# Wide mask term, values and scores in halves, the order of the quads and of the loads changed, in a two-layer cross-attention kernel

## The diff under test

The mask term of a layer-two quad becomes one 512-column matmul for each bank, over 6 rows, in place of 32 small ones; its flags come from a key mask that is laid out on the host. Scores are made two banks at a time, each half after one exponent of the quad before, and the maxima wait for a half each. Values are split in halves too, with projections or output products between them. The layer-one quads move from places 3 and 4 (from 0) to 2 and 3. The projections of pair 1 of layer two move behind scores(1), and the second load of cn, the masks, xn, wo and part of lora_b are issued later, behind waits. The output products of pair 1's layer one move ahead of the last quad's values.

```diff
-QUADS = [("second", 0, 0), ("second", 0, 1), ("second", 1, 0), ("first", 0, 0), ("first", 1, 0), ("second", 1, 1)]
...
+QUADS = [("second", 0, 0), ("second", 0, 1), ("first", 0, 0), ("first", 1, 0), ("second", 1, 0), ("second", 1, 1)]
+TURNED = (1, 2, 4, 6, 7, 8)
+RM_DONE = (1, 2, 2, 2, 3, 4)
+OT_DONE = (1, 2, 4, 6, 7, 8)
...
+        key_mask_sb = sb("key_mask_sb", [P, FLAGS])
+        flags = sb("flags", [P, PAIRS, 2, P], BF16)
...
             sp.dma_start(cn_sb[:, 0, HALF:], cn[0:P, HALF:]).then_inc(ld_cn[1], 16)
-            load_mask(0)
-            sp.dma_start(cn_sb[:, 1], cn[P:2 * P]).then_inc(ld_cn[2], 16)
+            sp.dma_start(key_mask_sb[:], key_mask).then_inc(ld_keys, 16)
             sp.dma_start(cT_sb[:], cT).then_inc(ld_c, 16)
             sp.dma_start(wkv_sb[:], wkv).then_inc(ld_wkv, 16)
             sp.dma_start(lora_b_sb[:, 0:2 * P], lora_b[:, 0:2 * P]).then_inc(ld_b, 16)
             for half in range(2):
                 sp.dma_start(wq_sb[:, :, 2 * half:2 * half + 2], wq[:, :, 2 * half:2 * half + 2]).then_inc(ld_wq[half], 16)
             sp.dma_start(lora_b_sb[:, 2 * P:2 * P + H], lora_b[:, 2 * P:2 * P + H]).then_inc(ld_bq, 16)
-            load_mask(1)
             sp.dma_start(consts_sb[:], consts).then_inc(ld_consts, 16)
-            for j in range(PAIRS):
-                sp.dma_start(xn_sb[:, j], xn[j * P:(j + 1) * P]).then_inc(ld_xn, 16)
-            sp.dma_start(wo_sb[:], wo).then_inc(ld_wo, 16)
-            sp.dma_start(lora_b_sb[:, 2 * P + H:], lora_b[:, 2 * P + H:]).then_inc(ld_bo, 16)
+            sp.wait_ge(pe_st, 4)
+            sp.dma_start(cn_sb[:, 1], cn[P:2 * P]).then_inc(ld_cn[2], 16)
...
                                          .rearrange("p (r d) -> p r d", r=4)).then_inc(ld_v0, 16)
+            load_mask(0)
+            sp.wait_ge(pe_fold, 4)
+            load_mask(1)
+            for j in range(PAIRS):
+                sp.dma_start(xn_sb[:, j], xn[j * P:(j + 1) * P]).then_inc(ld_xn, 16)
+            sp.wait_ge(pe_st, 6)
+            sp.dma_start(lora_b_sb[:, 2 * P + H:], lora_b[:, 2 * P + H:]).then_inc(ld_bo, 16)
+            for half in range(2):
+                sp.dma_start(wo_sb[:, 2 * half:2 * half + 2], wo[:, 2 * half:2 * half + 2]).then_inc(ld_wo[half], 16)
 
             sp.wait_ge(dv_out, 1)
...
             def scores(q):
 
                 layer, j, cq = QUADS[q]
-                if q:
-                    pe.wait_ge(ac_ex, 2 * q)
                 if layer == "second":
                     pe.wait_ge(ac_k1, 1 if q == 0 else j + 2)
                     if q == 0:
                 else:
                     pe.wait_ge(ac_k0, 2)
                     pe.wait_ge(ac_q0, j + 1)
...
+                for half in range(2):
+                    if q:
+                        pe.wait_ge(ac_ex, 2 * q - 1 + half)
                     for khi in range(2):
-                        for r in range(GROUPS):
-                            rows = slice(r * QD, r * QD + PARTS)
+                        for r in (2 * half, 2 * half + 1):
+                            rows = slice(r * QD, (r + 1) * QD)
                             for c in range(4):
-                                keys = (cq * 4 + c) * CH + khi * QD
...
                                 last = mm(SC[c * QD:(c + 1) * QD, r * H + khi * HALF:r * H + (khi + 1) * HALF],
...
+                                          weights, moving, start=(khi == 0), stop=(layer == "first" and khi == 1),
+                                          skip_group_check=True)
+                    if layer == "second":
+                        if half == 0:
+                            pe.wait_ge(dv_flags, 1)
+                            pe.wait_ge(ld_few, 16)
+                        for r in (2 * half, 2 * half + 1):
+                            rows = slice(r * QD, r * QD + 2 * PARTS)
+                            last = mm(bank(r), flags[rows, j, cq],
+                                      neg_sb[rows].unsqueeze(2).to_broadcast([2 * PARTS, 2, 4, CH]), start=False,
+                                      stop=True, skip_group_check=True)
+                    last.then_inc(pe_st, 1)
...
+            def values(q, half):
 
                 layer, j, cq = QUADS[q]
-                if layer == "second":
-                    pe.wait_ge(ac_v1, 2 * j + 2)
-                else:
-                    pe.wait_ge(ld_v0, 16 * 8 * PAIRS)
-                for r in range(GROUPS):
-                    if r % 2 == 0:
-                        pe.wait_ge(ac_ex, 2 * q + r // 2 + 1)
+                if half == 0:
+                    if q:
+                        pe.wait_ge(dv_tr, TURNED[q - 1])
+                    if layer == "second":
+                        pe.wait_ge(ac_v1, 2 * j + 2)
+                    else:
+                        pe.wait_ge(ld_v0, 16 * 8 * PAIRS)
+                        pe.wait_ge(ld_consts, 16)
+                pe.wait_ge(ac_ex, 2 * q + half + 1)
+                for r in (2 * half, 2 * half + 1):
...
-            pe.wait_ge(ld_w1[0], 16)
+            pe.wait_ge(ld_w1, 16)
             pe.wait_ge(ld_cn[0], 16)
             project_q1(0, HALF, 0, SC[:, 0:HALF])
             project_k1(0, HALF, 0, SC[:, H:H + HALF])
             pe.wait_ge(ld_cn[1], 16)
             project_q1(HALF, H, 0, V[:, H:H + HALF])
             project_k1(HALF, H, 0, V[:, 0:HALF])
-            pe.wait_ge(ld_w1[1], 16)
             project_v1(0, TX)
             scores(0)
-            pe.wait_ge(ld_cn[2], 16)
-            pe.wait_ge(ac_k1, 2)
-            project_k1(0, H, 1, V[:, 0:H])
             pe.wait_ge(ac_v1, 2)
-            project_q1(0, H, 1, X[:])
-            pe.wait_ge(ac_qm, 4)
-            pe.wait_ge(ac_k1, 3)
-            project_v1(1, V)
             pe.wait_ge(ld_a, 16)
             pe.wait_ge(ld_c, 16)
             low_rank(0, T[:, 0:HALF], [cT_sb[:, k, :] for k in range(KT)])
+            project_k0()
             fold(0)
-            project_k0()
+            project_v0(0)
             scores(1)
-            pe.wait_ge(ac_v1, 4)
-            values(0)
-            pe.wait_ge(ac_qm, 8)
-            project_v0()
-            fold(1)
+            pe.wait_ge(ac_qm, 4)
+            values(0, 0)
+            project_v0(1)
+            values(0, 1)
             pe.wait_ge(ld_x, 16)
             pe.wait_ge(ac_k0, 2)
             low_rank(1, T[:, HALF:], [xT_sb[:, k, :] for k in range(KT)])
             pe.wait_ge(ac_v0, 2)
             pe.wait_ge(ld_wq[0], 16)
             project_q0(0, range(2))
-            scores(2)
-            pe.wait_ge(dv_tr, 1)
-            values(1)
+            fold(1)
             pe.wait_ge(ld_wq[1], 16)
             project_q0(0, range(2, 4))
             finish_q0(0)
-            fold(2)
+            scores(2)
+            values(1, 0)
+            pe.wait_ge(ld_cn[2], 16)
+            project_k1(0, H, 1, T[:, 0:H])
+            values(1, 1)
             pe.wait_ge(ac_q0, 1)
             project_q0(1, range(2))
-            scores(3)
-            pe.wait_ge(dv_tr, 2)
-            values(2)
+            fold(2)
+            pe.wait_ge(ac_k1, 3)
+            project_q1(0, H, 1, T[:, 0:H])
             project_q0(1, range(2, 4))
             finish_q0(1)
+            scores(3)
+            values(2, 0)
+            pe.wait_ge(ac_qm, 8)
+            pe.wait_ge(ac_q0, 2)
+            project_v1(1, TX)
+            values(2, 1)
             fold(3)
-            pe.wait_ge(ld_consts, 16)
+            pe.wait_ge(ac_v1, 4)
             mm(T[:, 0:1], w1bias_sb, b1v_sb, **ONE).then_inc(pe_bias, 1)
-            pe.wait_ge(ac_q0, 2)
+            pe.wait_ge(dv_on, 1)
+            outputs1(0, 0, opens=True)
             pe.wait_ge(dv_on, 2)
-            outputs1(0, 0, opens=True)
+            outputs1(0, 1)
             scores(4)
-            pe.wait_ge(dv_tr, 3)
-            values(3)
-            outputs1(0, 1)
+            values(3, 0)
+            pe.wait_ge(dv_on, 3)
+            pe.wait_ge(dv_beff, 1)
+            low_rank(2, T[:, 0:P], [o0[:, 0, r] for r in range(KT)])
+            pe.wait_ge(ld_wo[0], 16)
+            outputs0(0, range(1))
+            values(3, 1)
+            outputs0(0, range(1, 2))
             fold(4)
+            pe.wait_ge(ld_wo[1], 16)
+            outputs0(0, range(2, 4))
+            scores(5)
+            values(4, 0)
+            finish_outputs0(0, closes=True).then_inc(pe_out, 1)
             pe.wait_ge(dv_on, 4)
-            pe.wait_ge(dv_beff, 1)
-            low_rank(2, T[:, HALF:HALF + P], [o0[:, 0, r] for r in range(KT)])
-            pe.wait_ge(ld_wo, 16)
-            outputs0(0, range(2))
-            scores(5)
-            pe.wait_ge(dv_tr, 5)
-            values(4)
-            outputs0(0, range(2, REP))
-            finish_outputs0(0, closes=True).then_inc(pe_out, 1)
+            low_rank(2, T[:, 0:P], [o0[:, 1, r] for r in range(KT)])
+            values(4, 1)
+            pe.wait_ge(ac_low, 4)
+            outputs0(1, range(1), opens=True)
             fold(5)
```

(154 more changed lines are left out.)

## The program it belongs to

```python
# layer one ("first" in the kernel): 32 heads of 16, 8 key/value heads, keys over 128 rows of context
# with low-rank terms: lora(x, W, A, B) = x @ W + 2 * (x @ A @ B)
q, k, v = lora(x, Wq, Aq, Bq), lora(ctx, Wk, Ak, Bk), lora(ctx, Wv, Av, Bv)
attn = softmax(q k^T / sqrt(16))
x = x + lora(attn v, Wo, Ao, Bo)
# layer two ("second"): 8 heads of 8, chunks of 64 of the 512 columns, on q = k = v = ctx only
qh, kh, vh = ctx^T W_in^T + b_in                       # split in three
scores = qh kh^T / sqrt(8) + where(mask > 0, 0, -1e9)  # mask of the keys
out = (softmax(scores) vh) @ W_out^T + b_out
out = transpose(out) * mask + x
return (out - mean(out)) * rsqrt(var(out) + 1e-5)      # over the 512 columns
```

## Baseline

| | before |
|---|---|
| time, median of 3 (lowest to highest) | 92.17 us (91.86 to 92.64) |
| time of the profiled execution | 92.14 us |
| span of the profiled core (6, the slowest) | 90.3 us |
| spans of the 8 cores | 87.1 to 90.3 us |
| TensorE matmul busy | 68.6 us (76%), 1490 matmuls |
| VectorE busy | 43.4 us (48%) |
| ScalarE busy | 25.5 us (28%) |
| chain that ended last | PE 44%, issue 23%, DVE 16%, DMA 7% |

### Profiler output for the unedited kernel

One profiled execution on the slowest core, in us unless ns is written; L12 is line 12 of the kernel. 1 busy time (PEld: TensorE's weight loads), 2 busy tenths in 40 slices (PEclk: granted clock), 3 DMA queues, 4 the chain that ended last, 5 costly groups with the idle time before them and its releaser, 6 DMA issues.

```text
span 90.3 us, 3266 instructions; the slowest of 8 cores (87.1 to 90.3 us)
## 1 busy us (share of the span) xinstructions
PE 68.6 (76%) x1490; PEld 49.8 (55%) x1490; DVE 43.4 (48%) x98; ACT 25.5 (28%) x40; POOL 6.2 (7%) x13
## 2 busy tenths in 40 slices
PE   5993998990049985993799989794299999899500
PEld 5963746770049965782796977453043645464100
DVE  0050295000886200079700998199910599919550
ACT  0639534992300055000082008200710002601020
POOL 7391000000000000000000000000000000020020
PEclk9999999999955599999999999999966999999999
DMA  1549998999951000111110000000000000000303
GB/s 20 180 148 304 388 294 214 307 234 291 324 215 52 0 7 0 14 12 15 13 16 4 7 0 11 0 7 0 0 0 0 7 0 0 11 0 7 116 0 116
DMA packets 6718, 7.53 MB, mean 83 GB/s; under 512 B 2864, under 2 KB 5168, under 8 KB 6576
## 3 DMA queue, kind: packets, MB, share of 16 engines
q1 hardware_dynamic: 5840, 6.64, 24.8%
q10 hardware_dynamic: 864, 0.68, 2.7%
HBM read 6.66 MB, written 0.52 MB: 80 GB/s over the span
## 4 chain that ended last, share of the span: by engine, by line
PE 44%; issue 23%; DVE 16%; DMA 7%; ACT 4%; ACTq 1%; POOLq 1%; POOL 1%
PE sc L364 10%; PE tx L324 9%; DMA w_sb<-in_w 7%; PE pv L414 6%; DVE mp L679 4%; PE tx L316 4%; PE tx L443 4%; ACT pT L572 3%; PE sc L389 3%; PE tx L332 2%; PE tx L307 2%; DVE ot L734 2%; PE sc L375 1%; DVE mT L702 1%; DVE tr L709 1%
## 5 line engine op out<-in xcount | busy, mean ns | idle before, releaser
L679 DVE TRANSPOSE_TENSOR_REDUCE mp<-sc 128x32 f32<-128x1024 f32 x12 | 14.3, 1228 | 22.3 <-PE sc L375 15.6
L572 ACT ACTIVATE pT<-sc 128x1024 f32<-128x1024 f32 x12 | 11.6, 1025 | 24.5 <-PE sc L389 24.5
L324 PE MATMUL tx<-xT_sb,wq_sb 128*128 128x128 f32 x64 | 8.7, 284 | 3.6 <-issue 2.3
L414 PE MATMUL pv<-pT,v1b 64*32 64x64 f32 x512 | 6.9, 240 | 5.6 <-issue 5.6
L324 PEld LDWEIGHTS tx<-xT_sb,wq_sb 128*128 128x128 f32 x64 | 7.6, 191 | 4.7 <-issue 2.7
L414 PEld LDWEIGHTS pv<-pT,v1b 64*32 64x32 f32 x512 | 5.9, 112 | 7.2 <-issue 6.9
L443 PE MATMUL tx<-wo_sb,o 128*128 128x512 f32 x16 | 9.3, 712 | 0.4 <-DVE o L739 0.4
L389 PE MATMUL sc<-mT,few_sb 128*128 128x128 bf16 x96 | 6.4, 219 | 1.4 <-DVE mT L702 1.4
L389 PEld LDWEIGHTS sc<-mT,few_sb 128*128 128x128 bf16 x96 | 5.8, 98 | 2.8 <-DVE mT L702 2.1
L655 POOL TENSOR_TENSOR rstd<-vare,minus_half 128x1 f32<-128x1 f32 x2 | 1.1, 553 | 79.1 <-DVE vare L764 79.1
L364 PE MATMUL sc<-qm,k 32*32 32x256 f32 x256 | 6.3, 404 | 0.0
(11 more groups left out here) (89 smaller groups left out, 89.6 us busy)
## 6 DMA issues: line engine op xcount, KB each, us to landing
wq_sb<-in_wq SPq DMA_DIRECT2D x2, 512.0 KB, 12.8
wo_sb<-in_wo SPq DMA_DIRECT2D x1, 1024.0 KB, 13.5
mk_sb<-in_mask SPq DMA_DIRECT2D x4, 128.0 KB, 7.8
cT_sb<-in_cT SPq DMA_DIRECT2D x1, 512.0 KB, 7.8
wkv_sb<-in_wkv SPq DMA_DIRECT2D x1, 512.0 KB, 8.6
xT_sb<-in_xT SPq DMA_DIRECT2D x1, 512.0 KB, 10.7
lora_b_sb<-in_lora_b SPq DMA_DIRECT2D x2, 256.0 KB, 13.4
xn_sb<-in_xn SPq DMA_DIRECT2D x2, 256.0 KB, 10.5
```

Source lines behind the costliest of these rows:

```text
L324: mm(X[:, r * P:(r + 1) * P], wq_sb[:, k, r, :], xT_sb[:, k, tokens], start=(r == 0 and k == 0), stop=False)
L414: last = mm(to, v1b[rows, j, blk, :], p[rows, cols], start=(khi == 0), stop=(khi == 1))
L572: f(pT[:, q % 2, half * 2 * H:(half + 1) * 2 * H], SC[:, half * 2 * H:(half + 1) * 2 * H], ACT.Exp, scale=scale).then_inc(ac_ex, 1)
L679: v.tensor_reduce(mp[:, 2 * half:2 * half + 2].rearrange("p g k e -> p (g k e)"), SC[:, half * 2 * H:(half + 1) * 2 * H].rearrange("p (b q ...
```

## Measured

Change in run time: -4.1%.

| | before | after |
|---|---|---|
| time, median of 4 (lowest to highest) | 92.41 us (91.86 to 93.06) | 91.11 us (88.52 to 93.48) |
| ratio of the undisturbed executions, 95% interval | 1 | 0.959 (0.947 to 0.971) |
| time of the profiled execution | 92.14 us | 88.52 us |
| spans of the 8 cores | 87.1 to 90.3 us | 83.9 to 86.7 us |

Two of the change's four executions ran undisturbed (88.52 and 88.77 us), the other two had one core with a long stretch at a lower granted clock (93.45 and 93.48 us), so the ratio, which rests on undisturbed executions alone, is the measure. The change is faster by 4.1%, some 3.8 us, where 10 us were forecast.

What follows compares the result with a forecast made beforehand. TensorE, busy 68.6 of 90.3 us, was taken to bound the kernel. The terms 3.5 + 2.5 + 1.5 + 2 + 2.5 + 0.5 - 2.5 summed to 10 us gained, so 82.2 us, range 77.5 to 87.5.

Steps and rivals of the forecast that it cites:

- The hole in the first quad's values: Middle of values(0): TensorE's 5.60 us wait, read as instructions queued behind loads, shrinks to some 2 us; 3.5 us gained.
- The clock behind the hole: Directly behind the hole in values(0): matmuls run at half the granted clock; 2.5 us more gained from the clock.
- The start: Kernel start: first score no longer waits for w1's second half, and pair 1's projections leave; 1.5 us gained.
- Scores behind the first exponent: Two or three quads with VectorE's chain exposed: scores starting behind the first exponent gain about 1 us each; 2 us.
- The halves cost 2.5 us: Scores in six quads: a half uses 8 array tiles, not 16; up to 6 us of TensorE, 2.5 charged.
- The mask term, booked as a gain of 0.5 us: Mask of the layer-two quads: 32 small matmuls become 4; 0.5 us gained.
- The end: Kernel end: layer one's outputs move ahead of the last values, so the last join comes some 2.5 us earlier.
- The strongest way to slower: Hole stays, halved scores cost all 6 us, layer one's values wait for rearranging transfers: 93.5 us; slower given 0.04.

## Review

### Why the prediction was wrong

The direction was right, the size was not: 10 us were forecast and 3.8 us came. Main cause of what was measured: holding back late loads is what made the kernel faster, since with only the loads of xn, wo and the last part of lora_b issued early again its ratio to the kernel before was 0.997, against 0.959. The rest of the change comes to about nothing, and its largest cost is that scores and layer one's values in halves put some 6.4 us of work onto a TensorE that had just lost its gaps. The loads alone are not enough either: in the kernel before, with only these three moved back, the fastest of five executions took 91.46 us, no less than the kernel before beside it.

- **The hole in the first quad's values, 3.5 us forecast.** Right in that the loads bear on it, and undersized. It was 5.0 to 5.8 us on the eight cores and is gone. In the kernel before, with only the three loads moved back, it shrank to 1.8 to 4.1 us at the same matmul, and a hole of 1.5 to 5.0 us came up near 50 us, where the moved loads ran. A second hole of 1.2 to 2.5 us near 41 us, which the forecast did not count, went too; no run separates what closed it.
- **The clock behind the hole, 2.5 us forecast.** Failed. The half clock at 26 to 32 us went, and a new one came, on the slowest core at 12.8 to 20.3 us (0.54). The forecast took the clock to be tied to that hole. Before, the projections of pair 1 stood between the first scores and the low-rank product; without them TensorE does 32-row tiles and then waits 0.2 to 1.4 us, and 8 matmuls of 128x256 take 3.4 to 3.8 us. With 22 matmuls of no use in that gap they took 2.0 us on all cores. The Trainium skill's page "TensorE: Matmul & The Clock Gate", section "Part 1: The HAM clock gate", says that a gate holds TensorE at half rate unless recent activity releases it; the trace agrees on six of eight cores, where the filled gap kept the rate (on two it fell before and came back in time).
- **The start, 1.5 us forecast.** Failed. The first maxima begin 1.0 us earlier (10.15 for 11.12 us), but pair 0's key product now stands ahead of the first fold, and the low-rank product waits for a later load (lora_a took 8.6 to 10.6 us to land, for 6.8 to 7.7 before) and what follows runs at half clock. On the slowest cores the first fold begins at 18.90 us, where it began at 14.91, and the second quad's scores at 21.44 us, where they began at 18.16.
- **Scores behind the first exponent, 2 us forecast.** Failed: from 14.5 to 70.3 us the chain hardly leaves TensorE, so an earlier start of VectorE buys little. With the scores made whole again, after both exponents, they waited 0.2 to 0.8 us in all for exponents, and the kernel was faster (0.943). The forecast counted a saving on the chain through VectorE and savings in TensorE's gaps as a sum, though once the gaps are filled only TensorE's own work counts.
- **The halves cost 2.5 us.** The term that was most mis-sized. In the chain a layer-two quad's scores and mask went from 1.73 to 2.68 us (four times 0.95), layer one's scores from 1.43 to 1.78 us (twice 0.35), and layer one's values, which the forecast left out, take 2.02 us in halves and 1.06 us whole (twice 0.96): 3.8 + 0.7 + 1.9 = 6.4 us. The mask term, booked as a gain of 0.5 us, is within this a cost: 0.64 us a quad in place of 0.30, and 0.33 with the scores whole. What differs is the placing: the scores of one half use rows 0 to 63 of the array, those of the other rows 64 to 127, and the values of layer one two of its four column groups each. The values of layer two, whose halves each use all the row and column groups that the whole uses, cost little by it: 1.42 us a quad in the chain before, twice 0.79 us after. The Trainium skill's page "TensorEngine Tiling (Array Packing)", section "Tile-to-Partition Mapping", ties each of the 16 tiles of 32x32 to fixed partitions, so a half of the scores has 8 of them; the trace agrees, as 32 matmuls of a half took 1.02 us and all 64 in one piece 1.43 us.
- **The end, 2.5 us forecast.** Failed. From the end of the last exponent to the last join it was 6.6 us (78.24 to 84.83) and is 7.2 us (73.78 to 80.97). The output products that moved ahead of the last values stand in TensorE's order up to 75.7 us, so that the values start 1.9 us after the last exponent, where it was 1.3 us.

Undoing the halves of the scores alone gave 0.943; undoing those of layer one's values as well, with the value projection put where TensorE does not wait for it, 0.932. TensorE's busy time fell by 4.5 and by 6.2 us, mean of the eight cores, so the 6.4 us are borne out as work; the mean span fell by 2.3 and by 4.0 us, since waits for loads, for exponents and for VectorE's maxima take its place. The strongest way to slower (the hole stays, the halved scores cost 6 us, layer one's values wait for their transfers) was partly right: the halved scores and mask did cost 4.5 us, but the hole went, and no value of layer one waited for its rearranging transfers.

What stays open is what the lower clock in the first 20 us costs in the end. With the gap filled the second quad's scores began at 17.0 to 19.4 us, in the change at 18.0 to 21.4 us, but the slowest core then had a hole of 2.12 us as the late loads ended, with half clock behind it, and three of four executions took 94.2 to 96.8 us. Open is also whether the hole is a wait for instructions: its length follows the loads, the wait itself is not seen.

### What to carry to other kernels

When a change fills the gaps of the engine that sets the end, forecast its busy time first and the gaps second; savings on a chain through other engines are not added to it. Cutting a step in halves to start it earlier is free only if a half can still use every tile of the array: let each half use all row and column groups, or leave the step whole. A hole with no semaphore at its end, at the same instruction on every core, is worth a look at which transfers run then. Moving the loads moves the hole if another such place lies where they then run, so the trace has to be read again after the move.

### What the runs showed of the hardware

- A hole in TensorE's stream keeps its place and changes its length with the transfers that run at that time: 5.0 to 5.8 us with all loads early, 1.8 to 4.1 us with 1.8 MB moved back, and 1.5 to 5.0 us at another place, at most 0.58 us before, once the moved loads ran there. In the changed kernel it was absent on all eight cores with these loads late, and 0.9 to 2.9 us on seven with them early. Bulk loads are not the only company: a hole of 1.2 to 2.5 us stood where only 11 to 17 GB/s were moved. The instruction queue shows in the profile as a few transfers of 16 KB; that the hole is their wait is inferred from this, not seen.
- Half clock came behind work in 32x32 tiles with a gap of only 0.2 to 1.4 us on all eight cores of the change, and the matmuls behind it ran at full clock on all eight when 1.4 us of full-array matmuls stood in the gap. With layer one's values whole, half clock came on seven of eight cores behind a wait of 1.0 to 1.1 us near 44 us.
- With that gap filled, six cores had spans of 83.0 to 85.3 us, and one had 88.0 us, behind a hole of 2.12 us and half clock. The slowest of eight cores sets the time, so a gain on the middle core need not be one.
